# Second attention of a four-layer decoder kernel: query heads taken in two halves, value and output products reordered behind the last transposes

### What does this kernel compute?

```python
q = hidden_state @ Wq + bq                      # 112 x 512: 32 heads of 16
k = encoder_hidden_state @ Wk + bk              # 375 x 128: 8 heads of 16
v = encoder_hidden_state @ Wv + bv
scores = einsum('bkgld,bksd->bkgls', q, k) / 4 + mask
attn = softmax(scores, axis=-1)                 # 32 x 112 x 375
out = einsum('bkgls,bksd->bkgld', attn, v)      # 112 x 512
out = out @ Wo + bo
x = out + hidden_state
return (x - mean(x)) * rsqrt(var(x) + 1e-6) * gamma + beta
```

### Which lines change?

The loop runs over eight units instead of eight key heads. A unit is two key heads (`cp`, one parity `a`) with two of the four j (`jp`), so still four score products of 376 columns, twelve transposes and three copies. The units 0 to 3 hold j = 0, 1 of all key heads, the units 4 to 7 hold j = 2, 3.

- `pick_pair` runs eight times on two j each instead of four times on two and twice on four. The first ones need the first half of the query alone; the second half's projection, turning and picking are put between and behind them.
- Value products work on two j (224 columns), one parity for all three tiles in a call: (0, 0) behind unit 2, (0, 1) behind unit 4, (1, 0) behind the last transposes, then (1, 1). There are twelve steps of four products instead of six of twice the columns.
- The first half's row sums are inverted, spread and turned in the loop (units 3 and 4), its division and its split are in unit 5. The spreading (`rz_wide`) goes from VectorE to GpSimd.
- The output product is six products of 512 columns for the first half (`out1_first`, bank `t_ps`) and twelve of 256 columns for the second (`out1_last`). VectorE adds the first bank to the residual, then the two column halves.
- The transposes use three banks instead of four, the turned probabilities 12 tiles instead of 16. The second half of the result is stored by ScalarE's queue.

```diff
-ORDER = [2 * p + a for a in range(2) for p in range(PAIRS)]
+UNITS = [(jp, a, cp) for jp in range(2) for a in range(2) for cp in range(2)]
+LAST = len(UNITS) - 1
...
-PT_TILES = 16
+PT_TILES = 12
...
+HEADS1 = (slice(0, 2), slice(2, 3), slice(3, 4))
...
+        def unit_item(u, i):
+            jp, a, cp = UNITS[u]
+            c, j = 2 * cp + i // 2, 2 * jp + i % 2
+            return c, a, j, u % PS * J + i
...
@@ GpSimd, behind the split of the last weight block @@
+            for jp in range(2):
+                js = slice(2 * jp, 2 * jp + 2)
+                pool.wait_ge(z1_inv, jp + 1)
+                pool.tensor_copy(rz_wide[:, js, :, :], zsum1[:, js, :].unsqueeze(3).broadcast_to([S, 2, KV, HS])).then_inc(z_wide, 1)
...
@@ ScalarE @@
+            queries1_hi(0)
             picked_out(0, 0)
+            queries1_hi(1)
+            picked_out(2, 0)
+            exps1(0, range(0, 3))
+            picked_out(0, 1)
+            exps1(0, range(3, 4))
+            exps1(1, range(0, 2))
+            picked_out(2, 1)
+            exps1(1, range(2, 4))
...
+            for u in range(len(UNITS)):
+                probs1_out(u, 0)
+                if u + 2 <= LAST:
+                    exps1(u + 2, range(0, 1))
+                if u == 4:
+                    sums1_out(0)
+                if u == 5:
+                    heads1_hi(0)
+                if u + 2 <= LAST:
+                    exps1(u + 2, range(1, 3))
+                probs1_out(u, 1)
+                if u + 2 <= LAST:
+                    exps1(u + 2, range(3, J))
+                probs1_out(u, 2)
+            sums1_out(1)
+            heads1_hi(1)
+            heads1_hi(2)
+            act.wait_ge(fin, 3)
+            act.dma_start(out_d[:, D // 2:D], x_sb[:, D // 2:D]).then_inc(out_stored, 16)
...
@@ TensorE @@
+            def heads1_out(jp, a):
+
+                if jp + a == 0:
                     pe.wait_ge(v1_out, NT)
+                if jp == 1 and a == 0:
+                    pe.wait_ge(o_norm, 1)
+                first = 2 * (2 * jp + a)
+                for t in range(NT):
+                    wait_probs(pe, first, t)
+                    wait_probs(pe, first + 1, t)
+                    rows = P if t < NT - 1 else T - (NT - 1) * P
+                    for c in range(PAIRS):
+                        n = NT * (first + c // 2) + t
+                        mm = pe.matmul(o_ps[2 * HS * c:2 * HS * (c + 1), 2 * jp * S:2 * (jp + 1) * S], v_wide[0:rows, t, 2 * c + a, :],
+                                       pT1[n % PT_TILES][0:rows, c % 2 * 2 * S:(c % 2 + 1) * 2 * S],
+                                       start=(a + t == 0), stop=(a == 1 and t == NT - 1))
+                    mm.then_inc(pv1_mm, 1)
...
+            def out1_first():
+
+                for h in range(2):
+                    for l, r in PASSES:
...
+                        mm = pe.matmul(t_ps[0:S, :], oT_s[:, l, h, :], weights(("LO", 0), r)[:, h, :],
+                                       start=(h + l + r == 0), stop=(h == 1 and l == 1))
+                mm.then_inc(y_mm, 1)
+
+            def out1_last():
+
+                passes = [(0, r, half, h) for h in (2, 3) for half in range(2) for r in range(2)] + [
+                    (1, 0, half, h) for half in range(2) for h in (2, 3)]
+                for l, r, half, h in passes:
+                    if half + r == 0:
+                        if l == 0 or h == 2:
+                            pe.wait_ge(o_lo if l else o_hi, 2 * GROUPS + h)
+                        else:
+                            pe.wait_ge(o_lo, 2 * GROUPS + 3)
...
+                    mm = pe.matmul(y1_ps[half][0:S, 0:D // 2], oT_s[:, l, h, :], weights(("LO", 0), r)[:, h, cols],
+                                   start=(l + r == 0 and h == 2), stop=(l == 1 and h == 3))
...
             queries1(0)
-            queries1(1)
+            queries1(1, range(0, 2))
             queries1_turn(0)
-            values1(2, range(0, 2))
-            queries1_turn(1)
+            queries1(1, range(2, 4))
             pick_pair(0, 0)
             pick_pair(1, 0)
-            values1(2, range(2, 4))
-            pick_pair(0, 1)
+            values1(2, range(0, 1))
             scores1(0, 0)
             scores1(0, 1)
-            pick_pair(1, 1)
+            pick_pair(2, 0)
+            queries1_turn(1)
+            values1(2, range(1, 4))
+            pick_pair(3, 0)
             scores1(0, 2)
             scores1(0, 3)
-            pick_pair(2, WHOLE)
-            pick_pair(3, WHOLE)
...
+            pick_pair(0, 1)
+            pick_pair(1, 1)
+            pick_pair(2, 1)
+            pick_pair(3, 1)
+            for n in range(J):
+                scores1(1, n)
+            for u in range(len(UNITS)):
+                for n in range(J):
+                    if u + 2 <= LAST:
+                        scores1(u + 2, n)
+                    if n < NT:
+                        probs1_turn(u, n)
+                    if u == 4 and n == 1:
+                        sums1_turn(0)
+                if u in (2, 4, LAST):
+                    heads1_out(*{2: (0, 0), 4: (0, 1), LAST: (1, 0)}[u])
+            sums1_turn(1)
+            heads1_out(1, 1)
+            out1_first()
+            out1_last()
...
@@ VectorE @@
+            queries1_out(0)
+            queries1_lo(0)
+            queries1_out(1)
             picked_out(1, 0)
+            masked(0, range(0, 1))
+            queries1_lo(1)
+            masked(0, range(1, 2))
+            picked_out(3, 0)
+            masked(0, range(2, 3))
+            picked_out(1, 1)
+            masked(0, range(3, 4))
+            masked(1, range(0, 1))
+            picked_out(3, 1)
+            masked(1, range(1, 4))
...
+            for u in range(len(UNITS)):
+                if u == LAST:
+                    sums1_inverse(1)
+                if u == 5:
+                    heads1_norm(0)
+                if u + 2 <= LAST:
+                    masked(u + 2, range(0, 2))
+                probs1_out(u, 0)
+                probs1_out(u, 1)
+                if u + 2 <= LAST:
+                    masked(u + 2, range(2, J))
+                if u == 3:
+                    sums1_inverse(0)
+                probs1_out(u, 2)
+                if u == 5:
+                    heads1_lo(0)
+            heads1_norm(1)
+            heads1_norm(2)
+            heads1_lo(1)
+            heads1_lo(2)
+            dve.wait_ge(y_mm, GROUPS + 1)
...
+            dve.tensor_tensor(x_sb[:, :], x_sb[:, :], t_ps[0:S, :], ALU.add).then_inc(y_add, 1)
```

More of the change, by code:

```diff
@@ L79, with pt_free @@
 DVE_BLOCKS = [name for name in BLOCKS if name not in POOL_BLOCKS]
-PT_TILES = 16
+PT_TILES = 12
 PT_EARLY = 14
 RAW_FREE = 4 * D
+HEADS1 = (slice(0, 2), slice(2, 3), slice(3, 4))
 assert BLOCK["LO", 0] % RAW == 0
[L84 to L102, removed]
+PICKED = [(c, jp) for jp in range(2) for c in range(PAIRS)]
+QH_ACT = [(c, jp) for c, jp in PICKED if c % 2 == 0]
+QH_DVE = [(c, jp) for c, jp in PICKED if c % 2]
+PT_ACT = [(u, t) for u in range(len(UNITS)) for t in range(NT) if t == 0 or t == 2 and u % 4 == 3]
+PT_DVE = [(u, t) for u in range(len(UNITS)) for t in range(NT) if (u, t) not in PT_ACT]
+def pt_free(u, t):
+    return NT * ((u - PT_TILES // NT) // 2) + t + 1
 def low_count(name, chunk):
@@ L349, in _ @@
             sp.dma_start(gb, gb_d.partition_broadcast(S)).then_inc(gb_loaded, 16)
[L350 to L353, removed]
+            sp.wait_ge(fin, 2)
+            sp.dma_start(out_d[:, 0:D // 2], x_sb[:, 0:D // 2]).then_inc(out_stored, 16)
             sp.wait_ge(out_stored, 32)
@@ L743, in _, with queries1_hi @@
                                ACT.Copy).then_inc(hb_hi, 1)
-            for half in range(2):
+            def queries1_hi(half):
                 act.wait_ge(qt_mm, GROUPS + half + 1)
@@ L771, in _, with picked_out, exps1 @@
-            picked_out(3, WHOLE)
-            exps1(1, range(J))
+            def picked_out(c, jp):
+                act.wait_ge(pick_mm, PICKED.index((c, jp)) + 1)
+                act.activation(qh_all[:, c, 2 * jp:2 * jp + 2], pick_out_ps(c, jp), ACT.Copy).then_inc(qh_act, 1)
+            def exps1(u, items):
+                for n in items:
+                    c, a, j, i = unit_item(u, n)
+                    act.wait_ge(max1_done, J * u + n + 1)
+                    act.activation(p_sb[:, i, 0:T], p_sb[:, i, 0:T], ACT.Exp, bias=nmax1[:, i:i + 1], scale=-1.0,
+                                   accum_out=zsum1[:, j, 2 * c + a:2 * c + a + 1]).then_inc(exp1, 1)
@@ L1124, in turn_x, with queries1 @@
                 mm.then_inc(ht_mm, 1)
-            def queries1(half):
+            def queries1(half, part=range(C)):
                 cols = slice(half * D // 2, (half + 1) * D // 2)
-                for c in range(C):
+                for c in part:
                     if half == 0:
@@ L1165, in pick_pair @@
                     picked(*PICKED[n - TB])
                 for l in range(2):
+                    if c == 0:
```

(153 more changed lines are left out.)

138 lines of the change are left out of this document (56 added, 82 removed).

### Where does the old version spend its time?

The page is one execution under the profiler, slowest core; times in us unless marked ns, Lnnn a source line. Parts: engine busy times, 40 slices in busy tenths (PEclk is TensorE's granted clock), DMA queues, the critical chain, the costliest instruction groups (busy, mean ns, idle before and its releaser), DMA issues.

```text
span 331.2 us, 5272 instructions; the slowest of 8 cores (326.6 to 331.2 us)
## 1 busy us (share of the span) xinstructions
PE 307.7 (93%) x1784; PEld 266.7 (81%) x1784; DVE 241.4 (73%) x527; ACT 209.6 (63%) x487; POOL 130.5 (39%) x144
## 2 busy tenths in 40 slices
PE   2998899999999999999999999999999997988972
PEld 2975888899899889879988988998888786966541
DVE  1575868868577857878777677688597798289944
ACT  3475667767547756637666756577687576179930
POOL 0138737464087053206606622660646700810001
PEclk9999999999999999999999999999999999599999
DMA  7996584463443643334374434635344479000000
GB/s 177 301 294 172 205 253 141 155 243 127 154 144 126 230 169 127 129 127 158 126 255 117 165 131 154 217 140 180 127 173 162 177 265 296 2 0 0 2 0 29
DMA packets 9129, 50.92 MB, mean 154 GB/s; under 512 B 1256, under 2 KB 1720, under 8 KB 3616
## 3 DMA queue, kind: packets, MB, share of 16 engines
q1 hardware_dynamic: 8848, 50.57, 45.5%
q0 software_dynamic: 256, 0.03, 0.1%
HBM read 50.33 MB, written 0.23 MB: 153 GB/s over the span
## 4 chain that ended last, share of the span: by engine, by line
PE 63%; issue 12%; DMA 8%; DVE 8%; POOL 4%; ACT 2%; SPq 1%; POOLq 0%; DVEq 0%; ACTq 0%
PE bank L803 41%; PE bank L838 9%; DMA w_raw<-in_w 6%; PE bank L842 4%; DVE w_split L1283 4%; PE bank L900 4%; PE bank L882 3%; DMA p_all<-in_wv 3%; PE bank L902 2%; POOL w_split L468 1%; PE bank L862 1%; POOL w_split L404 1%; ACT w_split L482 1%; DVE kT_s L1515 1%; POOL w_split L464 1%
## 5 line engine op out<-in xcount | busy, mean ns | idle before, releaser
L404 POOL TENSOR_TENSOR w_split<-w_raw,w_split 128x512 fp32r<-128x512 f32 x68 | 89.2, 1340 | 40.7 <-ACT w_split L482 21.8
L482 ACT ACTIVATE w_split<-w_raw 128x512 fp32r<-128x512 f32 x164 | 90.9, 628 | 6.8 <-DMA w_raw<-in_w 6.7
L803 PE MATMUL bank<-ctx_s,w_split 128*128 128x376 f32 x384 | 74.0, 338 | 0.9 <-DVE w_split L1283 0.9
L803 PE MATMUL bank<-w_split,ctx_s 128*128 128x512 f32 (+1 forms) x288 | 71.4, 396 | 0.6 <-DVE w_split L1283 0.6
L803 PEld LDWEIGHTS bank<-ctx_s,w_split 128*128 128x128 f32 x384 | 65.3, 188 | 1.9 <-DVE w_split L1283 1.2
L1283 DVE TENSOR_TENSOR w_split<-w_raw,w_split 128x512 fp32r<-128x512 f32 x96 | 65.0, 721 | 2.2 <-ACT w_split L482 2.1
L803 PEld LDWEIGHTS bank<-w_split,ctx_s 128*128 128x128 f32 (+1 forms) x288 | 52.5, 186 | 12.7 <-DVE w_split L1283 1.2
L395 POOL DMA_DIRECT2D v_s<-vbias_s x8 | 4.6, 569 | 72.6 <-DVE v_s L1283 72.6
L503 ACT ACTIVATE p_all<-bank,nmax 112x376 f32<-112x376 f32 x32 | 18.2, 572 | 17.3 <-DVE nmax L1304 17.3
L838 PE MATMUL bank<-w_split,hb_s 128*112 128x512 f32 x96 | 27.5, 403 | 0.7 <-POOL w_split L404 0.6
L510 ACT ACTIVATE pT_s<-bank 128x336 fp32r<-128x336 f32 x32 | 14.4, 450 | 19.8 <-PE bank L882 19.8
(11 more groups left out here) (143 smaller groups left out, 528.2 us busy)
## 6 DMA issues: line engine op xcount, KB each, us to landing
w_raw<-in_w SPq DMA_DIRECT2D x42, 1024.0 KB, 5.9
q_row<-in_qrow SPq DMA_DIRECT2D x9, 224.0 KB, 6.7
bo<-in_rows SPq DMA_DIRECT2D x1, 896.0 KB, 22.6
p_all<-in_first SPq DMA_DIRECT2D x2, 443.5 KB, 5.6
p_all<-in_first SPq DMA_DIRECT2D x1, 887.0 KB, 9.8
bo<-in_gb SPq DMA_DIRECT2D x1, 448.0 KB, 7.8
p_all<-in_pick SPq DMA_DIRECT2D x1, 264.0 KB, 8.2
p_all<-in_wv SPq DMA_DIRECT2D x1, 256.0 KB, 8.3
```

Source lines behind the costliest of these rows:

```text
L404: pool.tensor_tensor(lo, full, f32(hi), ALU.subtract).then_inc(w_lo_pool, 1)
L482: act.activation(hi, full, ACT.Copy).then_inc(w_hi, 1)
L803: mm = pe.matmul(out, l(a), r(b), start=(i == 0 and k == 0), stop=(i == len(pairs) - 1 and k == len(PASSES) - 1))
```

### How long did it take before?

| | value |
|---|---|
| time, median of 3 runs | 333.29 us (331.33 to 334.24) |
| the profiled execution: time | 333.98 us |
| the profiled execution: span of the slowest core (core 1) | 331.2 us |
| spans of the 8 cores | 326.6 to 331.2 us |
| granted TensorE clock, mean by core | 0.987 (core 1) to 0.995 |
| busy over the span: PE, DVE, ACT, POOL | 93%, 73%, 63%, 39% |
| second attention, from the first exponential to the last product's end, core 1 | 292.6 to 324.7 us |
| from there to the end of the span | 324.7 to 331.2 us |

### Did it help?

Change in run time: -0.6%.

The changed kernel takes 330.55 us (median of 18 runs, 329.13 us the lowest) where the kernel before, in 18 runs, takes 332.62 us. The ratio is 0.994, with a 95% interval of 0.9923 to 0.9957: 2.0 us faster (1.4 to 2.6 us), 0.6%. The profiled execution's slowest core spans 328.7 us instead of 331.2 us.

A forecast was written before the change was run, and what follows sets the result against it. Bounds taken: ScalarE and VectorE, both saturated in the second attention's loop, then a one-engine-at-a-time chain behind it. Tail 1.7 us plus loop's end 0.3 us sum to 2.0 us gained: 331.2 us, range 329.6 to 333.0.

The forecast's parts named there:

- the tail gains 1.7 us: Behind the loop: value products fill the last copy's time, first-half output products fill the 1.58 us gap; 1.7 us gained.
- the stretch that the prediction added up: From the last transposes' end, about 316.6: 1.25 + 0.3 + 1.25 + 1.35 + 1.55, last product at 322.3 instead of 324.68.
- VectorE's additions follow the first column half without much delay: At the tail's end: VectorE's four steps of 0.42 us end near 323.9, where they ended at 325.6.
- the first exponential comes 1 us earlier: At the loop's start: the first pick no longer waits for the second half's turn and split; about 1 us earlier.
- the loop's end therefore hardly moves, perhaps 0.3 us forward: Loop of the second attention: the earlier start against work added to saturated engines moves its end perhaps 0.3 us forward.
- The added work: In the loop: two ScalarE operations of about 0.36 us, more picks, VectorE division and reciprocal, unit 5 wait; about 0.9 us.
- The wait for value products in unit 5: In the loop's unit 5: a short wait, counted within the about 0.9 us of added work, no size of its own.
- The slower side that was named: In the loop: moved picks and unit 5's division stall score, maximum, exponential chain, about 4 us; 335.6 us; slower by over 1% 0.06.

### Why the prediction came true in its sum, and where its steps missed

The prediction was 331.2 us (329.6 to 333.0) and within 1%; the kernel takes 330.55 us, 0.6% faster. The main cause of the measured gain is the tail: value products now run while the last copies are made, and output products of the first half run under the division and split of the second half, where TensorE waited 1.58 us before. This part, from the last exponential to VectorE's last instruction, became 1.45 us shorter. With waits for the last copies and for the second half's split put back alone, the changed kernel took 333.59 us, slower than the kernel before (ratio 1.0026, 1.0003 to 1.0049). But the forecast gain of 2.0 us agrees with the measured 2.0 us only by luck, because errors cancelled: on a core at full clock the change gains 0.94 us, and about as much comes from something the prediction left out, the TensorE clock ahead of the loop. The closeness of the two times is luck in a second way: the forecast started from 333.29 us, the median of three runs, and the median of 18 is 332.62 us.

- The step that the tail gains 1.7 us held nearly: 1.45 us (13.92 to 12.47 us from the last exponential to VectorE's last instruction). In the stretch that the prediction added up, from the end of the last transposes to the last of VectorE's additions and statistics, it held fully: 9.01 us became 7.36 us, 1.65 us less. The term missed lies ahead of that stretch: with three banks instead of four for the transposes, the last unit's first ones wait for a ScalarE copy that stands behind the last exponential. With a fourth bank for them alone the tail was 12.09 us, 1.83 us shorter than before.
- The step that VectorE's additions follow the first column half without much delay held: the first half's addition of 0.69 us runs under the last products, and VectorE then has four steps of about 0.42 us.
- The step that the first exponential comes 1 us earlier held nearly: 0.77 us at full clock. It is passed on: with the first pick made to wait for both halves of the query again, the first exponential came 1.32 us later (0.55 us later than before the change) and the end 0.97 us later.
- The step that failed is "the loop's end therefore hardly moves, perhaps 0.3 us forward". The added work was put at 0.9 us. Against a start 1 us earlier that leaves 0.1 us and not the 0.3 us that went into the sum. The loop became 1.28 us longer, and its end lies 0.5 us later. The slots of ScalarE, each from its start to the next one's, account for it: 0.61 us for the row sums' copy (0.24) and the first half's split (0.37), 0.05 us for the picks (two small in place of one large), and 0.62 us that its exponentials waited for masks. Of these waits 0.38 us is in the first two slots, where the second half's query split and a pick's copy stood between the masks on VectorE, and 0.24 us is some 12 to 16 us into the loop, where VectorE had worked without a gap since its second mask. The wait for value products in unit 5, which the prediction counted in, and the division behind it cost ScalarE nothing: VectorE waited 0.28 us there, and no exponential near it came late. That ScalarE sets the loop's length held for the most part: three more copies there of 0.83 us in all, used by nobody, made it 0.63 us longer, the other 0.2 us being time in which ScalarE had waited for VectorE.
- The clock was left out. In the profile before, the two slowest cores ran at 1.2 GHz for over 6 us through the query projection, after TensorE had sat idle for 1.7 us behind the MLP, and lost 3.1 us; in the profile after, no core lost more than 1.43 us. The Trainium skill says in "TensorE: Matmul & The Clock Gate", Part 1, that the engine has two clocks, 1.2 and 2.4 GHz, that an idle engine falls back to the lower one, and that the moment of a change varies. The traces agree: both levels are there, and the low one came behind the idle time, on three of eight cores before and four of eight after, in two lengths. Eight products put into the idle time, with a result that nobody reads, made the kernel before 1.2 us faster (ratio 0.9965, 0.9938 to 0.9992), and no low stretch was left there in 16 profiled cores, 8 of the kernel before and 8 of the changed kernel with the same filling. That the clock cost the kernel before time is shown by this. That it makes up the rest of the 2.0 us is not: between the two kernels with the filling 1.3 us is left (0.9926 against 0.9965), where the cores at full clock give 0.94 us, and the intervals of about 1 us to each side also admit 2.0 us.

What stays open is whether the change makes the long stretch rarer or whether the profiled executions only fell so. Between the slowest cores of the two profiles 1.66 us of 2.59 us was the clock. Over all runs the slowest core's span fell by 2.1 us (330.8 to 328.7 us) and the average core's by 1.24 us (327.95 to 326.71 us), which fits, but the two sets were taken apart. Why the long one was in no profiled core of the changed kernel wasn't tried.

The slower side that was named, the moved picks and the division stalling the chain by 4 us, happened in one half and small: the start of the loop stalled by 0.38 us, and the division by nothing.

### What carries over to other kernels?

Where one engine has no idle time between two events, each operation added to it moves the end by up to its own slot, so price additions there singly (0.24 and 0.37 us here), and take from them only waits that the trace shows. Look also at where in the stretch an addition stands: a second engine that is nearly as full can be the one that sets the pace for a while, and then additions to the first cost less (0.63 of 0.83 us here). Before giving up a buffer, look for what now releases it at the very end: one bank less cost 0.38 us in the last unit, where a copy behind the last exponential had to free it. And when the time is that of the slowest of several cores, compare cores of the same clock for the mechanism, then look at what the clock adds to the slowest one.

### What did the runs show of the hardware?

TensorE's clock fell to 1.2 GHz after idle times of only 1.3 to 1.8 us on seven of sixteen cores (the profiles before and after), while other cores with 1.4 to 1.65 us of idle time kept 2.4 GHz. In the profiles with the tail and with the start undone, four cores kept it after 1.27 to 1.67 us, and one fell after 2.00 us. How long the clock stayed low didn't follow the idle time: long stretches came behind 1.71 and 1.75 us, short ones behind 1.77 and 2.00 us. With at most 0.79 us of idle time left by the filling, none of sixteen fell. More work, eight unread products of 1.00 us in all, made the kernel before 1.2 us faster. At full clock the stages repeat from core to core and from run to run within 0.05 us: a stretch of 44.2 us can be compared with another to about a thousandth by one profile, while the times of whole executions vary by 1%.
